# Low halves of the expert products from GpSimd to VectorE, the normalised x kept whole by a ScalarE copy, loops written out

## Chip, cores and metric

One core of one Trainium2 chip. The metric is device time in microseconds of one execution, as the median of the runs; smaller is better.

## What is computed

The input is 2 x 1024 token ids. `h` is [2, 1024, 512].

```python
h = where(text, tok_emb[x], codebook[x - 8000] @ proj_w.T)     # image tokens from 8000 on
# gated linear recurrence on n = layernorm(h)
gates = n @ W_in.T;  gate_x, gate_a = sigmoid(gates[:, :512]), sigmoid(gates[:, 512:])
a = exp(-8 * gate_a * softplus(a_param));  b = sqrt(1 - a**2) * gate_x * n
h += scan(h_t = a_t * h_{t-1} + b_t)                           # along the sequence
# mixture of 8 experts, top 2, on n = layernorm(h)
w = top2(softmax(n @ G));  gated = silu(n @ gate_w.T) * (n @ up_w.T)
h += down(gated * w) + lora_B(w * (n @ lora_A.T))
```

Float32 accuracy is kept on TensorE by splitting each operand into a high half (rounded to float32r) and a low half (the rest), and adding three products: hi*hi, hi*lo, lo*hi (`split_product`, L280 to L283).

## The kernel before, in words

**Tiles.** 2048 tokens are four blocks `b` = 0..3 of 512 tokens; a block is four token tiles `j` of 128. `hidden` holds all 16 token tiles, [128 tokens, 512]. Channel-major data (`xg_hi`, `xg_lo`, `x2_hi`, `x2_lo`, `chan`, `decay`, `mix`) is [128, 4 chunks, 512 tokens].

**Per block**, in the names of the code:
- `embed`: projected latents are added to the gathered text rows; then statistics on VectorE (L769, L773) and the inverse deviation on GpSimd (`inverse_std`, L1200, L1203).
- `norm_1` (VectorE, L796) normalises a tile, `turn_1` (TensorE, L312) turns it into a PSUM bank, `high_1` (ScalarE, L580) makes the high half of x, `low_1` (VectorE, L803) the low half, from the bank.
- `gate(b, m)`, m = 0..7: twelve matmuls of 512 columns each; `gate_tanh` (ScalarE) takes each from PSUM. `whole_x` (GpSimd, L1213, four times) adds high and low half of x into `chan`; `gate_x` (VectorE, L837) multiplies it with the gate. `decays`, `clamp`, `roots`, then `recur` (VectorE L849, and the scan L854) do the recurrence in `chan`.
- `turn_back` (TensorE, L343) turns the scan back, `mix_in` (VectorE, L791) adds it to `hidden`; then `norm_2`, `turn_2`, `high_2`, `low_2` as above, into `x2_hi`, `x2_lo`.
- `router_logits`, 21 small routing steps on VectorE, and `expert(b, c, g)`: eight products of twelve matmuls, one LoRA product, and five `spread` matmuls (L404) that bring the routing weights to the channels. `silu_up` and `weigh` (VectorE, L928 to L943) make the five products in `prod`. `high_prod` (ScalarE, L652) makes the high half in `xg_hi`, and GpSimd (L1226) the low half in `xg_lo`.
- `down_part`: three matmuls for each of five chunks and four token tiles; `finish` (VectorE, L948) adds to `hidden`, and SyncE stores the tile (L274).

**Order of the work.** It is written out by hand, one queue per engine, with semaphores. The loop runs i = 0, 1 (a hardware loop on each engine): `gates(i + 1)` with the `turn_back` and `turn_2` of block i inside it, `experts(i)` with the recurrence of block i + 1 inside it on VectorE, `down(i)` with `turn_1(i + 2)` inside it. After the loop come `gates(3)`, `experts(2)`, `down(2)` (with `turn_back(3)` and `turn_2(3)` inside), `experts(3)`, `down(3)`. A wait in the loop compares a semaphore with a register, and some are followed by an added count (`register_wait_ends`). The loop's end on VectorE:

```
                norm_1(i + 2, 1)
                finish(i, 0)
                finish(i, 1)
                norm_1(i + 2, 2)
                low_1(i + 2, 0)
                norm_1(i + 2, 3)
                low_1(i + 2, 1)
                finish(i, 2)
                low_1(i + 2, 2)
                finish(i, 3)
                low_1(i + 2, 3)
```

`gate(b, 0)` is made in two halves of 256 tokens; the second half waits for all four low tiles of x.

**Setup.** Seven pieces of the expert weights (512 KB each, `ffn_stage`) come in on SyncE's queue (L271) through borrowed buffers. ScalarE makes their high halves (`high_ffn`, L690), VectorE the low halves of pieces 0 to 4 (`low_ffn`, L959), GpSimd of pieces 5 and 6 (L1238). The last piece reuses the buffer of piece 1 and waits until the low halves of pieces 0 and 1 are done. In ScalarE's queue `high_ffn(6)` stands ahead of `gate_tanh(0, 3)`, `decays(0, 0)` and all that follows up to `roots(0)`; in VectorE's queue `low_ffn(3)` stands behind `norm_1(1, 0)`, `norm_1(1, 1)` and `gate_x(0, 1)`, and ahead of `clamp(0, 0)`. A VectorE memset (L1082) of the rows of block 3 stands ahead of `recur(0, 0)`; GpSimd gathers the text rows of blocks 2 and 3 behind it.

Of the kernel before, what the change touches and what calls it, by code (L numbers as in the profile page):

```python
# [55 lines left out]
ROUTE = 21  # L56


def tower_program(nc, ids, tok_emb, codebook, proj, w_in, a_param, router, w_ffn,
                  identity, selector, rank, out):  # L60
    ctx = ExitStack()
    with ctx:
# [28 lines left out]
        chan = sb("chan", [P, KC, BT])  # L91
        decay = sb("decay", [P, KC, BT])
# [39 lines left out]
        wait_carrier = sem("wait_carrier")  # L132
# [68 lines left out]
        x1_ready = sem("x1_ready")  # L201
        rstd1_ready = sem("rstd1_ready")
# [18 lines left out]
        ffn_stage = [chan[:, 2:4, :], prod[:, 0:2, :]]  # L221
        ffn_stage += [hidden[:, t:t + 2, :] for t in range(2 * TT, 4 * TT, 2)]
        ffn_stage += [prod[:, 0:2, :]]
        ffn_stage = [s.rearrange("p c t -> p (c t)") for s in ffn_stage]

        def x1_buffers(b):


            return (x2_hi, x2_lo) if isinstance(b, int) and b == 0 else (xg_hi, xg_lo)

        def turn_1_bank(b, j):

            return rows[j - 2] if isinstance(b, int) and b == 0 and j >= 2 else turn[j % 2]
# [20 lines left out]
        def _(sp):  # L254
# [24 lines left out]
        def _(pe):  # L279
# [67 lines left out]
            def gate(b, m):  # L347
# [3 lines left out]
                if isinstance(b, int) and b == 0:  # L351
# [7 lines left out]
                elif not (isinstance(b, int) and b == 0):  # L359
# [61 lines left out]
            def experts(b, after_gates):  # L421
# [10 lines left out]
                register_wait_ends(pe)  # L432
# [10 lines left out]
                register_wait_ends(pe)  # L443
# [117 lines left out]
            with pe.Fori(0, NB - 2) as i:  # L561
# [15 lines left out]
        def _(act):  # L577
# [6 lines left out]
            def high_1(b, j):  # L584
                high_x(b, j, turn_1_bank(b, j), x1_turned, x1_buffers(b)[0], x1_hi_ready)
# [177 lines left out]
        def _(dve):  # L763
            def statistics(b, j, stats, moments, added, done):

                for t in (j, j + 1):
                    dve.wait_ge(added, TT * b + t + 1)
                    register_wait_ends(dve)
                    dve.bn_stats(stats[:, t, :], hidden[:, TT * b + t, :]).then_inc(done, 1)  # L769
                for t in (j, j + 1):  # L770
                    dve.wait_ge(done, 2 * (TT * b + j) + 1 + t - j)
                    register_wait_ends(dve)
                    dve.bn_aggr(moments[:, t, :], stats[:, t, :]).then_inc(done, 1)  # L773

# [20 lines left out]
            def normalise(b, j, moments, rstd, done):  # L795
                dve.tensor_scalar(normed[:, j % 2, :], hidden[:, TT * b + j, :],  # L796
# [11 lines left out]
            def norm_1(b, j):  # L808
                first = isinstance(b, int) and b == 0
# [10 lines left out]
            def low_1(b, j):  # L820
                low_x(b, j, turn_1_bank(b, j), *x1_buffers(b), x1_hi_ready, x1_lo_ready)
# [123 lines left out]

# [395 lines left out]
```

## Time and profile before

| what | value |
|---|---|
| median of 3 runs | 345.76 us (345.29 to 346.6) |
| span of the profiled execution | 344.6 us, 4309 instructions |
| TensorE busy | 309.6 us, 90% |
| VectorE busy | 229.9 us, 67% |
| ScalarE busy | 129.7 us, 38% |
| GpSimd busy | 124.9 us, 36% |

The profile gives the span from the first to the last instruction, 344.6 us; the profiled execution's own whole time isn't listed beside it, and the median of the runs is 1.2 us above the span. Busy shares say which engine has least room, not who waits; the waits are read from the timelines and from the chain that ended last. A row of a timeline has the start in us from the span's start, the length, the engine, the line, the instruction and, in brackets, the idle time before it and what ended it. Matmuls overlap, so the start of one to the start of the next is what a matmul costs, 0.23 us for 512 columns.

### The profile page before, as it was taken

The page shows a single profiled execution, that of the slowest core. Times are in us where ns is not written, and L with a number is a line of the kernel's source. Part 1 is how long each engine was busy: PE and PEld are TensorE (multiplying, and loading weights), DVE is VectorE, ACT ScalarE, POOL GpSimd, SP SyncE. Part 2 cuts the span into 40 slices and gives each one's busy share as a digit, 9 for nine tenths or more (in the row PEclk, how much of TensorE's full clock was granted, in tenths as well). Part 3 has the DMA queues.
Part 4 walks back from the last instruction along what each step waited for, and adds up shares of the span by engine and source line. Part 5 has one row for each costly group of instructions (what it writes and reads, how often), then busy time and mean ns, then how long its engine had stood idle before and what let it go on. Part 6 is the DMA issues. An engine that isn't in the chain of part 4 may idle for free.

```text
span 344.6 us, 4309 instructions
## 1 busy us (share of the span) xinstructions
PE 309.6 (90%) x1446; PEld 244.2 (71%) x1446; DVE 229.9 (67%) x422; ACT 129.7 (38%) x201; POOL 124.9 (36%) x107
## 2 busy tenths in 40 slices
PE   0577976979799999999799999998899999999996
PEld 0356754858578778888578778886777777877784
DVE  5576889896978996306978995368445997364231
ACT  5133953851471731222572631214365421112210
POOL 6788869857600354002600352008000451001220
PEclk9999898999999999999999999999999999999999
DMA  3275520022000001100000001100000001100002
GB/s 111 82 265 176 201 62 1 7 77 79 0 3 0 0 2 61 61 0 0 0 0 0 0 0 61 63 1 0 0 3 0 0 2 61 61 3 0 0 30 91
DMA packets 6591, 13.47 MB, mean 39 GB/s; under 512 B 1738, under 2 KB 2073, under 8 KB 6576
## 3 DMA queue, kind: packets, MB, share of 16 engines
q1 hardware_dynamic: 4352, 10.05, 8.1%
q0 software_dynamic: 1792, 2.91, 3.1%
q10 hardware_dynamic: 432, 0.33, 0.3%
q8 instruction: 8, 0.13, 0.1%
q14 instruction: 7, 0.06, 0.0%
HBM read 10.90 MB, written 4.19 MB: 44 GB/s over the span
## 4 chain that ended last, share of the span: by engine, by line
PE 65%; DVE 16%; issue 7%; POOL 5%; DMA 1%; ACT 0%; DVEq 0%; POOLq 0%
PE ring L281 14%; PE ring L283 13%; PE ring L282 13%; PE rows L281 5%; PE rows L283 5%; PE rows L282 5%; DVE chan L837 3%; DVE normed L796 3%; PE turn L312 2%; PE ring L404 2%; POOL hidden L1173 2%; POOL rstd L1203 2%; DVE chan L854 1%; PE turn L343 1%; DVE ffn_lo L959 1%
## 5 line engine op out<-in xcount | busy, mean ns | idle before, releaser
L1226 POOL TENSOR_TENSOR xg_lo<-prod,xg_hi 128x512 fp32r<-128x512 f32 x20 | 33.8, 1696 | 85.8 <-ACT xg_hi L652 85.8
L281 PE MATMUL ring<-x_hi,ffn_hi 128*128 128x512 f32 x144 | 58.5, 406 | 0.0
L283 PE MATMUL ring<-x_hi,ffn_lo 128*128 128x512 f32 x144 | 56.3, 391 | 0.0
L282 PE MATMUL ring<-x_lo,ffn_hi 128*128 128x512 f32 x144 | 56.2, 391 | 0.0
L281 PE MATMUL ring<-xg_hi,win_hi 128*128 128x512 f32 (+1 forms) x108 | 41.0, 380 | 0.0
L1200 POOL TENSOR_SCALAR rstd<-moments 128x4 f32<-128x4 f32 (+1 forms) x9 | 2.4, 264 | 104.7 <-DVE moments L773 104.6
L283 PE MATMUL ring<-xg_hi,win_lo 128*128 128x512 f32 (+1 forms) x108 | 39.6, 367 | 0.0
L282 PE MATMUL ring<-xg_lo,win_hi 128*128 128x512 f32 (+1 forms) x108 | 39.6, 366 | 0.0
L281 PEld LDWEIGHTS ring<-x_hi,ffn_hi 128*128 128x128 f32 x144 | 27.0, 188 | 8.2 <-issue 2.9
L796 DVE TENSOR_SCALAR normed<-hidden,moments,rstd 128x512 f32<-128x512 f32 (+1 forms) x32 | 26.2, 839 | 9.0 <-POOL rstd L1203 8.7
L281 PE MATMUL rows<-ffn_hi,xg_hi 128*128 128x512 f32 x80 | 32.2, 403 | 0.0
L283 PEld LDWEIGHTS ring<-x_hi,ffn_lo 128*128 128x128 f32 x144 | 27.0, 188 | 6.1
L283 PE MATMUL rows<-ffn_hi,xg_lo 128*128 128x512 f32 x80 | 31.3, 391 | 0.0
L282 PE MATMUL rows<-ffn_lo,xg_hi 128*128 128x512 f32 x80 | 31.2, 390 | 0.0
L312 PE MATMUL turn<-ident,normed 128*128 128x128 f32 x120 | 18.5, 284 | 13.9 <-DVE normed L796 6.7
L282 PEld LDWEIGHTS ring<-x_lo,ffn_hi 128*128 128x128 f32 x144 | 27.1, 188 | 5.1
L948 DVE TENSOR_TENSOR hidden<-hidden,rows 128x512 f32 (+1 forms) x16 | 10.9, 687 | 26.7 <-PE rows L283 26.7
L312 PEld LDWEIGHTS turn<-ident,normed 128*128 128x128 f32 x120 | 13.5, 143 | 20.4 <-DVE normed L796 8.6
L1173 POOL DMA_INDIRECT latents<-codebook,image_idx x16 | 21.0, 1313 | 5.5 <-issue 4.2
L652 ACT ACTIVATE xg_hi<-prod 128x512 fp32r<-128x512 f32 x20 | 12.5, 631 | 27.7 <-DVE prod L943 27.7
L283 PEld LDWEIGHTS ring<-xg_hi,win_lo 128*128 128x128 f32 x108 | 20.4, 188 | 3.4
L791 DVE TENSOR_TENSOR hidden<-hidden,turn 128x512 f32 (+1 forms) x16 | 10.2, 681 | 18.6 <-PE turn L343 18.6
(147 smaller groups left out, 624.5 us busy)
## 6 DMA issues: line engine op xcount, KB each, us to landing
out<-hidden SPq DMA_DIRECT2D x16, 256.0 KB, 2.0
hidden<-w_ffn SPq DMA_DIRECT2D x4, 512.0 KB, 5.8
decay<-w_in SPq DMA_DIRECT2D x2, 512.0 KB, 4.7
mix<-w_in SPq DMA_DIRECT2D x2, 512.0 KB, 6.8
prod<-w_ffn SPq DMA_DIRECT2D x2, 512.0 KB, 3.6
chan<-w_ffn SPq DMA_DIRECT2D x1, 512.0 KB, 3.7
chan<-proj ACTq DMA_DIRECT2D x1, 256.0 KB, 4.8
latents<-codebook,image_idx POOLq DMA_INDIRECT x16, 2.6
```

The source lines that it names most:

```text
L281: pe.matmul(acc, w_hi, x_hi, start=first, stop=False)
L282: pe.matmul(acc, w_hi, x_lo, start=False, stop=False)
L283: return pe.matmul(acc, w_lo, x_hi, start=False, stop=last)
L312: mm = pe.transpose(bank[:, c * P:(c + 1) * P], normed[:, j % 2, c * P:(c + 1) * P], ident[:, :])
L404: pe.matmul(ring[bank][:, :], select[:, c, :], weights_T, start=True, stop=True).then_inc(spread_done, 1)
L652: act.activation(xg_hi[:, c, :], prod[:, c % 3, :], ACT.Copy)\
L791: dve.tensor_tensor(hidden[:, TT * b + t, :], hidden[:, TT * b + t, :], turn[(t + 1) % 2][:, :], ALU.add).then_inc(mixed, 1)
L796: dve.tensor_scalar(normed[:, j % 2, :], hidden[:, TT * b + j, :], moments[:, j, 0:1], rstd[:, j, :], ALU.subtract, ALU.mult)\
L837: dve.scalar_tensor_tensor(chan[:, c, :], mix[:, c, :], 1.0, chan[:, c, :], ALU.add, ALU.mult).then_inc(gated, 1)
L948: dve.tensor_tensor(hidden[:, TT * b + j, :], hidden[:, TT * b + j, :], rows[j % 2][:, :], ALU.add).then_inc(finished, 1)
L1173: pool.indirect_dma_start(out=dst(j), out_offset=None, in_=table, in_offset=bass.IndirectOffsetOnAxis(ap=idx[:, t:t + 1], axis=0), bounds_ ...
L1226: pool.tensor_tensor(xg_lo[:, c, :], prod[:, c % 3, :], xg_hi[:, c, :].bitcast(F32), ALU.subtract)\
```

## The change

1. `whole_x` moves to ScalarE for blocks 1 to 3: it copies the PSUM bank of `turn_1` once into a new buffer `whole` (float32). `high_1` and `low_1` then read `whole` instead of the bank, `turn_1` waits for the copy instead of for `low_1`, and `gate_x` reads `whole` into `chan`. In the loop two `whole_x` come ahead of two `high_1`. Block 0 stays as it was.
2. The low halves of the products (`low_prod`) go from GpSimd to VectorE, put between the steps of the recurrence.
3. `hidden` has three blocks instead of four, block 3 in the rows of block 0. The memset and the gather of block 3's text rows move on GpSimd into the second pass, behind a wait for the stores of block 0; VectorE's memset of those rows is gone.
4. Pieces 1 to 6 of the expert weights go through other buffers; piece 6 uses that of piece 3 and so waits for four low halves instead of two.
5. The loops are written out, and `register_wait_ends` is gone. GpSimd keeps `inverse_std`, `split_latents` and the gathers.

```diff
-        ffn_stage = [chan[:, 2:4, :], prod[:, 0:2, :]]
-        ffn_stage += [hidden[:, t:t + 2, :] for t in range(2 * TT, 4 * TT, 2)]
-        ffn_stage += [prod[:, 0:2, :]]
+        ffn_stage = [chan[:, 2:4, :], whole[:, 0:2, :], whole[:, 2:4, :]]
+        ffn_stage += [hidden[:, t:t + 2, :] for t in range(2 * TT, 3 * TT, 2)]
+        ffn_stage += [prod[:, 0:2, :], hidden[:, 2 * TT:2 * TT + 2, :]]
...
                 if n == 6:
-                    sp.wait_ge(ffn_lo_dve, 2)
+                    sp.wait_ge(ffn_lo_dve, 4)
...
-                    pe.wait_ge(x1_lo_ready, TT * b + j - 1)
+                    pe.wait_ge(x1_copied, TT * (b - 1) + j - 1)
...
+            def whole_x(b, j):
+                if b == 1 and j == 0:
+                    act.wait_ge(ffn_lo_dve, 3)
+                elif j == 0:
+                    act.wait_ge(gated, KC * b)
+                act.wait_ge(x1_turned, TT * b + j + 1)
+                act.activation(whole[:, :, j * P:(j + 1) * P],
+                               turn[j % 2][:, :].rearrange("p (c t) -> p c t", c=KC),
+                               ACT.Copy).then_inc(x1_copied, 1)
...
-            with act.Fori(0, NB - 2) as i:
+            for i in range(NB - 2):
                 gates(i + 1, True)
                 experts(i, True)
-                for j in range(TT):
+                for j in range(0, TT, 2):
+                    whole_x(i + 2, j)
+                    whole_x(i + 2, j + 1)
                     high_1(i + 2, j)
+                    high_1(i + 2, j + 1)
...
+                    dve.wait_ge(x1_hi_ready, TT * b + j + 1)
+                    dve.tensor_tensor(xg_lo[:, 0:KC, tok], whole[:, :, tok],
+                                      xg_hi[:, 0:KC, tok].bitcast(F32), ALU.subtract)\
+                        .then_inc(x1_lo_ready, 1)
...
+            def low_prod(b, n):
+                c = ORDER[n]
+                dve.wait_ge(prod_hi_ready, GC * b + n + 1)
+                dve.tensor_tensor(xg_lo[:, c, :], prod[:, c % 3, :],
+                                  xg_hi[:, c, :].bitcast(F32), ALU.subtract)\
+                    .then_inc(prod_lo_ready, 1)
...
-            dve.wait_ge(ffn_lo_pool, FW // PIECE - FFN_DVE)
-            dve.memset(hidden[:, 3 * TT:4 * TT, :], 0.0).then_inc(zeroed, 1)
             for c in range(KC):
                 recur(0, c)
...
-            with pool.Fori(0, NB - 2) as i:
+            for i in range(NB - 2):
                 split_latents(i + 2, i)
                 gates(i + 1)
-                experts(i, True)
+                if i == 1:
+                    pool.wait_ge(stored, 16 * TT)
+                    pool.memset(hidden[:, 0:TT, :], 0.0).then_inc(pool_set, 1)
+                    pool.wait_ge(pool_set, 8)
+                    gather_text(3)
+                next_std(i)
```

On VectorE, in `experts(i)` of the first pass, the queue from the second product's mask to the LoRA product read before (L849 and L854 are `recur`, L928 and L932 `silu_up`, L943 `weigh`):

```order
L849 TENSOR_TENSOR chan<-chan,mix 128x512 [waits mix_ready]
L854 SCALAR_TENSOR_TENSOR chan<-decay,carry,chan 128x512 [waits carried,b_ready]
L849 TENSOR_TENSOR chan<-chan,mix 128x512 [waits mix_ready]
L854 SCALAR_TENSOR_TENSOR chan<-decay,carry,chan 128x512 [waits b_ready]
L928 SCALAR_TENSOR_TENSOR prod<-prod,ring 128x512 [waits silu_tanh]
L931 REGISTER_ALU [waits gate_used]
L932 TENSOR_TENSOR prod<-prod,ring 128x512 [waits expert_done]
L942 REGISTER_ALU [waits up_used]
L943 TENSOR_TENSOR prod<-prod,ring 128x512 [waits spread_done]
```

The same place now (L879 and L884 are `recur`, L958 and L962 `silu_up`, L973 `weigh`, L979 `low_prod`):

```order
L879 TENSOR_TENSOR chan<-chan,mix 128x512 [waits mix_ready]
L884 SCALAR_TENSOR_TENSOR chan<-decay,carry,chan 128x512 [waits carried,b_ready]
L979 TENSOR_TENSOR xg_lo<-prod,xg_hi 128x512 [waits prod_hi_ready]
L879 TENSOR_TENSOR chan<-chan,mix 128x512 [waits mix_ready]
L884 SCALAR_TENSOR_TENSOR chan<-decay,carry,chan 128x512 [waits b_ready]
L958 SCALAR_TENSOR_TENSOR prod<-prod,ring 128x512 [waits silu_tanh]
L962 TENSOR_TENSOR prod<-prod,ring 128x512 [waits expert_done,gate_used]
L973 TENSOR_TENSOR prod<-prod,ring 128x512 [waits spread_done,up_used]
```

The first `low_prod`, with its wait for ScalarE's high half, stands between the first and the second chunk of the recurrence, ahead of `silu_up(0, 2)`.

On ScalarE, at the end of the first pass, the queue read before (L580 is `high_1`):

```order
L580 ACTIVATE xg_hi<-turn 128x4x128 [waits x1_turned]
L579 REGISTER_ALU
L580 ACTIVATE xg_hi<-turn 128x4x128 [waits x1_turned]
L579 REGISTER_ALU
L580 ACTIVATE xg_hi<-turn 128x4x128 [waits x1_turned]
L579 REGISTER_ALU
L580 ACTIVATE xg_hi<-turn 128x4x128 [waits x1_turned]
```

The same place now (L596 is `whole_x`, L588 `high_1`), with the first instruction of the next pass:

```order
L596 ACTIVATE whole<-turn 128x4x128 [waits x1_turned,gated]
L596 ACTIVATE whole<-turn 128x4x128 [waits x1_turned]
L588 ACTIVATE xg_hi<-whole 128x4x128 [waits x1_copied] x2
L596 ACTIVATE whole<-turn 128x4x128 [waits x1_turned] x2
L588 ACTIVATE xg_hi<-whole 128x4x128 [waits x1_copied] x2
L618 ACTIVATE mix<-ring 128x512 [waits gate_done,scanned]
```

The high half of token tile 2 now stands behind the copy of tile 3, which waits for `turn_1(2, 3)`, the last thing TensorE does in `down(0)`.

## Rows read from the trace of the kernel before

**Rows 1.** The chain that ended last, whole span, share by engine.
```profile
PE 65%; DVE 16%; issue 7%; POOL 5%; DMA 1%; ACT 0%; DVEq 0%; POOLq 0%
```

**Rows 2.** TensorE in order of time, gates(1): start us, us, line, instruction, count.
```profile
87.98 0.63 PE L312 MATMUL turn<-ident,normed 128*128 128x128 f32 x4
...
89.78 0.48 PE L281 MATMUL ring<-xg_hi,win_hi 128*128 128x512 f32 x1
...
95.28 0.48 PE L304 MATMUL rows<-proj_hi,latent_T 128*128 128x512 f32 x1
```

**Rows 3.** Chain that ended last: eight turning matmuls of turn_1(2,0) and turn_1(2,1).
```profile
134.65 0.87 PE turn L312 x8
```

**Rows 4.** VectorE (in brackets: idle before, releaser) and GpSimd timelines, gates(1).
```profile
86.31 2.94 DVE L796 TENSOR_SCALAR normed<-hidden,moments,rstd 128x512 f32 x2 [1.61 <-POOL rstd L1203]
...
86.26 5.82 POOL L1213 TENSOR_TENSOR chan<-xg_hi,xg_lo 128x512 f32<-128x512 f32 x4
```

**Rows 5.** Timelines of VectorE, ScalarE and TensorE, experts(0) and the start of down(0).
```profile
117.02 0.67 DVE L849 TENSOR_TENSOR chan<-chan,mix 128x512 f32<-128x512 f32 x1
...
118.92 0.66 DVE L928 SCALAR_TENSOR_TENSOR prod<-prod,ring 128x512 f32<-128x512 f32 x1
...
117.59 0.62 ACT L652 ACTIVATE xg_hi<-prod 128x512 fp32r<-128x512 f32 x1
...
120.65 0.39 PE L281 MATMUL ring<-x_hi,ffn_hi 128*128 128x512 f32 x1
...
127.50 0.50 PE L281 MATMUL rows<-ffn_hi,xg_hi 128*128 128x512 f32 x1
```

**Rows 6.** Timelines of ScalarE, VectorE and TensorE, end of the first loop pass.
```profile
135.12 1.09 ACT L580 ACTIVATE xg_hi<-turn 128x512 fp32r<-128x512 f32 x2 [5.33 <-PE turn L312]
...
143.29 0.60 ACT L580 ACTIVATE xg_hi<-turn 128x512 fp32r<-128x512 f32 x1 [3.25 <-PE turn L312]
...
143.92 0.69 DVE L803 TENSOR_TENSOR xg_lo<-turn,xg_hi 128x512 fp32r<-128x512 f32 x1 [0.38 <-ACT xg_hi L580]
...
144.66 0.39 PE L281 MATMUL ring<-xg_hi,win_hi 128*128 128x256 f32 x1
```

**Rows 7.** Timelines of SyncE queue, ScalarE, VectorE and TensorE in the setup.
```profile
43.64 0.34 SPq L271 DMA_DIRECT2D prod<-w_ffn  x1
...
47.28 1.06 ACT L690 ACTIVATE ffn_hi<-prod 128x1024 fp32r<-128x1024 f32 x1 [4.51 <-DMA prod<-w_ffn]
...
49.43 0.80 ACT L615 ACTIVATE decay<-decay,ap_sb 128x512 f32<-128x512 f32 x1
...
54.64 3.41 DVE L959 TENSOR_TENSOR ffn_lo<-hidden,ffn_hi 128x1024 fp32r<-128x1024 f32 x1
...
69.74 0.62 DVE L849 TENSOR_TENSOR chan<-chan,mix 128x512 f32<-128x512 f32 x1
...
77.45 1.09 PE L343 MATMUL turn<-ident,chan 128*128 128x128 f32 x8 [2.42 <-DVE chan L854]
```

**Rows 8.** GpSimd timeline; costliest groups (busy, mean ns); DMA issues (us to landing).
```profile
65.56 1.83 POOL L1278 MEMSET hidden<- 128x2048 f32 x1
...
L1173 POOL DMA_INDIRECT latents<-codebook,image_idx x16 | 21.0, 1313 | 5.5 <-issue 4.2
...
hidden<-tok_emb,text_idx POOLq DMA_INDIRECT x16, 3.2
```

**Rows 9.** VectorE and TensorE timelines, experts(2) and down(2).
```profile
278.44 1.05 DVE L859 TENSOR_TENSOR carry<-chan,keep 128x4 f32<-128x4 f32 x1
...
288.38 1.06 PE L312 MATMUL turn<-ident,normed 128*128 128x128 f32 x8 [0.50 <-DVE normed L796]
```

**Rows 10.** Windows: span, length, busy of PE PEld DVE ACT POOL, PEclk, DMA, GB/s.
```profile
52.00:56.00 4.00, 4.00 (x13) 3.38 (x14) 4.00 (x2) 1.78 (x3) 4.00 (x2) 0.58 0.00 0
...
75.00:80.00 5.00, 2.58 (x17) 2.25 (x16) 4.26 (x7) 0.60 (x1) 2.00 (x2) 1.00 0.23 66
```

**Rows 11.** The chain that ended last, written-out part, a piece inside mix_in(3,0).
```profile
281.35 0.46 issue
```

More of the change, by code:

```diff
@@ L91, in tower_program @@
         chan = sb("chan", [P, KC, BT])
+        whole = sb("whole", [P, KC, BT])
         decay = sb("decay", [P, KC, BT])
@@ L213, in tower_program, with row @@
         ROWS_IN = 16 * TT
+        def row(b, j):
+            return (b % SLOTS) * TT + j
         def piece(n):
@@ L269, in _ @@
                 if n == 6:
-                    sp.wait_ge(ffn_lo_dve, 2)
+                    sp.wait_ge(ffn_lo_dve, 4)
                 sp.dma_start(ffn_stage[n], w_ffn[:, piece(n)]).then_inc(ffn_in[n], 16)
-            with sp.Fori(0, T // P) as t:
+            for t in range(T // P):
                 sp.wait_ge(finished, t + 1)
-                sp.dma_start(out[t], hidden[:, t, :]).then_inc(stored, 16)
+                sp.dma_start(out[t], hidden[:, t % (SLOTS * TT), :]).then_inc(stored, 16)
             sp.wait_ge(stored, 16 * (T // P))
@@ L297, in project @@
             def project(b, j):
-                pe.wait_ge(latent_T_ready, j // 2 + 1 if isinstance(b, int) and b == 0 else b + 2)
+                pe.wait_ge(latent_T_ready, j // 2 + 1 if b == 0 else b + 2)
                 for t in (j, j + 1):
@@ L316, in turn_1 @@
             def turn_1(b, j):
-                if j >= 2 and not (isinstance(b, int) and b == 0):
-                    pe.wait_ge(x1_lo_ready, TT * b + j - 1)
+                if j >= 2 and not (b == 0):
+                    pe.wait_ge(x1_copied, TT * (b - 1) + j - 1)
                 elif j >= 2:
@@ L350, in gate @@
                 x_hi, x_lo = x1_buffers(b)
-                if isinstance(b, int) and b == 0:
+                if b == 0:
                     pe.wait_ge(win_hi_ready, m + 1)
@@ L358, in gate @@
                     pe.wait_ge(tanh_done, 2 * KC * b + m - 3)
-                elif not (isinstance(b, int) and b == 0):
+                elif not (b == 0):
                     pe.wait_ge(tanh_done, 2 * KC * (b - 1) + m + 5)
@@ L600, in gate_tanh @@
             def gate_tanh(b, m):
-                if not (isinstance(b, int) and b == 0):
+                if not (b == 0):
                     act.wait_ge(scanned, KC * (b - 1) + m // 2 + 1)
@@ L739, in _ @@
             gate_tanh(0, 5)
+            whole_x(1, 0)
+            whole_x(1, 1)
             high_1(1, 0)
@@ L743, in _ @@
             gate_tanh(0, 6)
+            whole_x(1, 2)
+            whole_x(1, 3)
             high_1(1, 2)
@@ L795, in normalise @@
             def normalise(b, j, moments, rstd, done):
-                dve.tensor_scalar(normed[:, j % 2, :], hidden[:, TT * b + j, :],
+                dve.tensor_scalar(normed[:, j % 2, :], hidden[:, row(b, j), :],
                                   moments[:, j, 0:1], rstd[:, j, :], ALU.subtract, ALU.mult)\
@@ L808, in norm_1 @@
             def norm_1(b, j):
-                first = isinstance(b, int) and b == 0
+                first = b == 0
                 if first and j in (0, 2):
@@ L1116, in experts @@
                     recur(b + 1, 0)
+                low_prod(b, 0)
+                if recur_next:
                     recur(b + 1, 1)
@@ L1121, in experts @@
                     recur(b + 1, 2)
+                low_prod(b, 1)
                 silu_up(b, 3)
@@ L1125, in experts @@
                     recur(b + 1, 3)
+                low_prod(b, 2)
                 weigh(b, 3)
                 weigh(b, 4)
-            with dve.Fori(0, NB - 2) as i:
+                low_prod(b, 3)
+                low_prod(b, 4)
+            for i in range(NB - 2):
                 gates(i + 1, True)
@@ L1178, in gather_text @@
             def gather_text(b, done=text_in, tiles=range(TT)):
-                gather(b, text_idx, tok_emb, VOCAB, lambda j: hidden[:, TT * b + j, :], done, tiles)
+                gather(b, text_idx, tok_emb, VOCAB, lambda j: hidden[:, row(b, j), :], done, tiles)
             def gather_latents(b, done=latents_in, tiles=range(TT)):
@@ L1265, in _ @@
             pool.wait_ge(small_lo_ready, 1)
-            whole_x(0, 0)
-            whole_x(0, 1)
+            whole_x_0(0)
+            whole_x_0(1)
             pool.wait_ge(pool_set, 6)
@@ L1271, in _ @@
             pool.wait_ge(ffn_lo_dve, 1)
-            whole_x(0, 2)
-            whole_x(0, 3)
+            whole_x_0(2)
+            whole_x_0(3)
             for n in range(FFN_DVE, FW // PIECE):
```

81 lines of the change are left out of this document (36 added, 45 removed).

## The prediction

> **What bounds the kernel now.** I read the chain that ended last first: TensorE carries 65% of it, VectorE 16%, and 7% is called "issue" [rows 1]. So TensorE is the bound for most of the span, and a change to other engines pays only where TensorE waits. I then went through TensorE's timeline for such places. Between the start of the block 1 recurrence and the end there are few: inside each `gates(b)`, around `turn_2`, and once in `down(2)` [rows 9]. In the setup there is one more, at the first `turn_back` [rows 7].
>
> In `gates(1)` the first pair of `turn_2` starts at 87.98 and the next matmul at 89.78; that is the first of the twelve of gate 7, and the projection behind the second pair starts at 95.28 [rows 2]. A pair that waits for nothing costs 0.87 [rows 3]. So the pairs lose 1.80 - 0.87 = 0.9 and 5.50 - 12 x 0.23 - 0.87 = 1.9 us, some 2.7 together with the rounding (0.23 is one 512-column matmul, start to start). The reason stands beside it: GpSimd runs its four `whole_x` for 5.82 us from 86.26, and VectorE's two `normed` take 2.94 us from 86.31 [rows 4], 1.47 each. The Trainium skill, SBUF — State Buffer, section "SBUF: two separate sides", says why: VectorE and GpSimd take a shared port pair as a lock, and the loser blocks for the whole instruction. By that rule, the trace agrees, since each `normed` costs about one `whole_x`, 1.46 us.
>
> **The change, term by term.** Every distance is in the time of the old trace.
>
> *Gates.* Without `whole_x` on GpSimd, VectorE's `normed` are ready 2 us earlier and all that follows on VectorE too; ScalarE's `high_2` then comes straight behind each turn. `gates(1)` gives back 2.7, and I take the same for `gates(3)`: **-2.7** each. Bounds: 1.8 if one pair still waits, 3.0 at most.
>
> *`gates(2)` is different.* GpSimd now clears block 0's rows and gathers block 3's text there, just when the inverse deviation is ready. The memset takes 1.83 [rows 8] and sits where the first `whole_x` sat, so the first `normed` is again late: I give back only 0.2 of the 0.9. Four gathers of 1.31 follow, and the last lands 3.2 after its issue [rows 8]: 86.3 + 1.8 + 0.3 + 3 x 1.3 + 3.2 = 95.5 in block 1's times. TensorE wants `embed`'s first add for `project(3, 2)` at about 95.6, and the add takes 0.7: a wait of 0.6 to 1.2, taken 0.9. Sum of `gates(2)`: -2.7 + 0.7 + 0.9 = **-1.1**; bounds -2.7 and +1.5 (gathers slowed by VectorE's work).
>
> *`experts(0)` and `experts(1)`.* VectorE gets five `low_prod`. No row shows one on VectorE; the nearest is a 512-column subtraction or product, 0.67, of which 0.6 counts start to start [rows 5]. The first waits for ScalarE's high half, which ends at 117.59 + 0.62 = 118.2 [rows 5], while VectorE stands ready at 117.0. So VectorE loses 1.2 + 0.6 there, and `silu_up(0, 2)`, before at 118.92, starts at 120.75 and frees its bank at 121.4. `expert(3, 1)` wanted that bank at 120.65 [rows 5]: TensorE waits 0.8, with the restart 0.9. Behind it VectorE's queue grows by another 0.6 for `low_prod(1)`; `recur(3)` ends and `low_prod(2)` is ready at 130.1. TensorE reaches the third chunk of `down_part(0, 0)` at 127.50 + 6 x 0.23 + 0.9 = 129.8 [rows 5]: 0.3 to 0.4 more. The last two low halves are in time. **+1.3** each. Bounds: 0 (if ScalarE's high half comes before VectorE asks), 2.5 (if all of the lateness is passed on).
>
> *End of the pass.* Before, ScalarE made the high half of tile 3 at 143.29, VectorE's low half started at 143.92, and TensorE began the second half of `gate(2, 0)` at 144.66, as early as its own work allowed [rows 6]. Now ScalarE does three things behind that turn: copy of tile 3, high half of tile 2, high half of tile 3. Two copies end 1.09 from the start, so 0.49 each [rows 6]: high half of tile 2 at 144.4, of tile 3 at 144.9. On VectorE `low_1(2, 2)` starts at 144.4, `finish(0, 3)` at 145.0 and `low_1(2, 3)` at 145.65, done at 146.3. TensorE waits 146.3 - 144.66 = **+1.7**, twice (blocks 2 and 3). Bounds 1.0 and 2.2.
>
> *`experts(2)` and `down(2)`.* Here VectorE's lateness is on the path in full: `mix_in(3)` follows the last `low_prod`, and the deviation, `norm_2` and `turn_2(3, 0)` follow that; TensorE waits for it even now, 0.50 [rows 9]. VectorE is late by 1.1 (first wait) + 5 x 0.6 = 4.1, less 0.7, since the carry product that now takes 1.05 beside GpSimd [rows 9] will take some 0.2. **+3.4**. Bounds 1.5 and 4.5. `experts(3)` has no recurrence, VectorE idles there: 0.
>
> *Setup.* This is the largest term. Before, piece 6 was issued at 43.64, and ScalarE had it at 47.28, 3.6 us later, after idling 4.5 [rows 7]. Now the issue waits for `low_ffn(3)`. That starts at 54.64 on VectorE [rows 7]; its 3.41 were made of GpSimd's subtraction on piece 6, which now can't have begun, so I take 1.2 (twice 0.6) and 55.8. ScalarE gets the piece at 55.8 + 3.6 = 59.5. Behind `high_ffn(6)` stand in its queue, up to `roots`: 13 tanh and copies (5 `gate_tanh`, 4 `whole_x`, 4 `high_1`) at 0.49, 8 exponentials at 0.80 less 0.1 overlap [rows 7], one table load of about 1.3 and the piece itself, 1.0: 6.4 + 5.6 + 1.3 + 1.0 = 14.3. The first root starts at 73.9 and is there at 74.7. `recur(0, 0)` starts then, not at 69.74 as before, and `turn_back(0, 0)` at 82.5, not 77.45 [rows 7]. **+5.1**. VectorE's memset of 1.8 in front of `recur` is gone, but it lay beside this. TensorE's gate 7 and `gates(1)` up to m = 3 end at about 80.5, inside the wait. Bounds: +0.4 (if the piece isn't waited for: four copies for the memset) and +7 (a load of 5.5 us).
>
> *Written-out loops.* One ScalarE table load per pass goes, beside idle time. The register waits cost TensorE nothing I can find: 0, bounds -2 and +1.
>
> **Sum.** 5.1 - 2.7 + 1.3 + 1.7 - 1.1 + 1.3 + 1.7 - 2.7 + 3.4 = +8.0. The span 344.6 becomes 352.6; the median of the runs lies 1.2 above the span, so **353.8 us**, 2.3% slower.
>
> **Rivals.**
> - *The setup wait isn't passed on* (the recurrence of block 0 starts near 70). For it: ScalarE idles a lot there now. Against: everything behind `high_ffn(6)` is in one strict queue. The setup is then +0.4 and the time 349.1.
> - *The queues get lighter by the removed counts* (ends faster). 7% of the span, 24 us, stands as "issue" on the chain [rows 1], mostly between the adds and statistics of a tile, where an added count follows each wait. If half of it were cost of registers and counts, the sum would be 8 - 12 = -4, 341.8. It decides from 9.7 us on, where the kernel is faster than before by over 0.5%. Against it: the same 0.46 piece stands in the written-out part behind the loop [rows 11], which has no registers.
> - *More half-speed stretches.* Between 52 and 56 the granted clock is 0.58 on average [rows 10], that is 0.84 of the time at 1.2 GHz, 1.7 us of matmul lost; it follows waits of TensorE. In the setup the new wait hides such a stretch, but behind the new waits at the end of a pass and in `down(2)` up to three could come, 1.7 each: 357.2 for two. The Trainium skill, TensorE: Matmul & The Clock Gate, section "What's actually happening", says that activity releases a throttle that is otherwise on; by that rule TensorE's waits of 1.7 us or more are candidates. Against it: the clock stayed at full speed from 75 to 80 [rows 10], with the 2.42 us wait ahead of 77.45 [rows 7] in it.
> - *VectorE absorbs the low halves* (expert terms near their lower bounds): 353.8 - 2.6 - 1.9 = 349.3.
>
> **Chances.** Forecast as summed, within 2 us: 0.55. Setup wait not passed on 0.10, expert terms absorbed 0.12, half-speed stretches 0.12, lighter queues 0.06, anything else 0.05. A measurement of this kernel tells 0.5% (1.7 us) from no change. Faster: 0.07, from the lighter queues and a little of the rest. Same needs two of the cheaper cases together: 0.07. Slower: 0.86. The range takes in the cheaper setup or cheaper experts at the low end and two half-speed stretches at the high end: 348.8 to 357.6.
>
> **What would show it.** In the new profile: ScalarE idle for some 16 us ahead of `high_ffn(6)`, `turn_back(0, 0)` near 82.5; no TensorE wait at `turn_2` in blocks 0 and 2, `normed` near 0.5; VectorE waiting about 1.2 for ScalarE at the first `low_prod`, TensorE about 0.9 ahead of `expert(3, 1)`; TensorE waiting about 1.7 inside `gate(2, 0)` and `gate(3, 0)`; `turn_2(3, 0)` 3.4 later against `experts(2)`. The forecast is wrong if `turn_back(0, 0)` comes before 79, or if the loop's pass gets shorter by more than 2 us.

## The result, and the profile after

The changed kernel takes **353.23 us** (median of 4 runs, 353.19 to 353.3) against 345.52 for the kernel before beside it (4 runs, 345.05 to 346.6): a ratio of 1.0208, 95% interval 1.0184 to 1.0232. It is 2.1% slower; the forecast was 353.8 and the range 348.8 to 357.6. The profiled execution spans 351.4 us, 6.8 more than the one of before.

The first row below is the busy time of the changed kernel, the second the chain that ended last, by engine.

```profile
PE 310.1 (88%) x1446; PEld 244.6 (70%) x1446; DVE 226.0 (64%) x441; ACT 132.4 (38%) x212; POOL 73.7 (21%) x76
...
PE 58%; DVE 16%; ACT 9%; issue 6%; POOL 6%; DMA 3%; POOLq 0%; DVEq 0%; ACTq 0%
```

GpSimd lost 51 us of work and VectorE did not become busier, since its own operations got shorter beside an idle GpSimd. The time rose all the same, and what rose with it is in the chain: ScalarE 9% and DMA 3%, where [rows 1] had 0% and 1%. A wait for a transfer and the work behind it have come onto the path.

**Setup.** Timelines of the changed kernel, in the order in which one row hands on to the next.

```profile
52.88 1.21 DVE L996 TENSOR_TENSOR ffn_lo<-hidden,ffn_hi 128x1024 fp32r<-128x1024 f32 x1
...
54.12 0.33 SPq L271 DMA_DIRECT2D hidden<-w_ffn  x1
...
57.59 1.06 ACT L703 ACTIVATE ffn_hi<-hidden 128x1024 fp32r<-128x1024 f32 x1 [15.10 <-DMA hidden<-w_ffn]
...
62.05 1.11 PE L312 MATMUL turn<-ident,normed 128*128 128x128 f32 x4 [8.40 <-ACT whole L596]
...
65.07 0.78 PE L281 MATMUL ring<-x_hi,win_hi 128*128 128x512 f32 x1
...
66.44 2.46 DVE L873 TENSOR_SCALAR mix<-mix 128x512 f32<-128x512 f32 x1
...
66.79 1.82 POOL L1306 MEMSET hidden<- 128x2048 f32 x1
...
70.05 0.68 DVE L866 SCALAR_TENSOR_TENSOR chan<-mix,chan 128x512 f32<-128x512 f32 x1
...
70.23 0.60 ACT L618 ACTIVATE decay<-ring 128x512 f32<-128x512 f32 x1 [1.41 <-PE ring L283]
...
73.70 2.57 ACT L636 ACTIVATE mix<-mix,quarter 128x512 f32<-128x512 f32 x4
...
82.74 0.66 PE L343 MATMUL turn<-ident,chan 128*128 128x128 f32 x4 [1.49 <-DVE chan L884]
```

The fourth low half (`low_ffn(3)`) ends, SyncE issues piece 6, and ScalarE, idle for 15.10 us, has it 3.47 after the issue. In [rows 7] it had waited 4.51. `turn_back(0, 0)` comes at 82.74, where [rows 7] has 77.45: 5.3 later. The next rows are windows of the changed kernel, columns as in [rows 10].

```profile
52.00:56.00 4.00, 1.65 (x8) 1.00 (x6) 2.09 (x2) 0.00 (x0) 0.41 (x1) 1.00 0.21 39
56.00:60.00 4.00, 0.00 (x0) 0.00 (x0) 0.13 (x1) 2.40 (x4) 1.27 (x1) 0.50 0.23 92
60.00:64.00 4.00, 1.11 (x4) 0.71 (x4) 2.78 (x4) 4.00 (x8) 3.24 (x3) 0.50 0.02 3
64.00:70.00 6.00, 5.67 (x16) 4.68 (x17) 6.00 (x7) 4.82 (x9) 4.90 (x4) 0.53 0.03 7
```

TensorE idles for 8.40 us and comes back at a granted clock of 0.50, that is 1.2 GHz. Gate 7 of block 0, from 65.07 on, is made almost wholly at that clock: the window from 64 to 70 shows 0.53.

**The loop.** Timelines of the changed kernel: `gates(1)`, `experts(0)`, end of the pass, `gates(2)`, `down(2)`.

```profile
91.25 1.00 DVE L814 TENSOR_SCALAR normed<-hidden,moments,rstd 128x512 f32<-128x512 f32 x2 [1.49 <-POOL rstd L1241]
...
93.25 1.03 PE L312 MATMUL turn<-ident,normed 128*128 128x128 f32 x8
...
120.75 0.69 DVE L979 TENSOR_TENSOR xg_lo<-prod,xg_hi 128x512 fp32r<-128x512 f32 x1 [1.06 <-ACT xg_hi L665]
...
124.00 0.50 PE L281 MATMUL ring<-x_hi,ffn_hi 128*128 128x512 f32 x1 [0.69 <-DVE prod L958]
...
147.33 1.14 ACT L588 ACTIVATE xg_hi<-whole 128x512 fp32r<-128x512 f32 x2
...
149.20 0.69 DVE L844 TENSOR_TENSOR xg_lo<-whole,xg_hi 128x512 fp32r<-128x512 f32 x1
...
149.94 0.39 PE L281 MATMUL ring<-xg_hi,win_hi 128*128 128x256 f32 x1 [1.70 <-DVE xg_lo L844]
...
168.01 1.81 POOL L1314 MEMSET hidden<- 128x2048 f32 x1
...
168.09 2.46 DVE L814 TENSOR_SCALAR normed<-hidden,moments,rstd 128x512 f32<-128x512 f32 x2 [1.47 <-POOL rstd L1241]
...
178.37 1.28 DVE L801 TENSOR_TENSOR hidden<-hidden,rows 128x512 f32<-128x512 f32 x2 [1.80 <-DMA hidden<-tok_emb,text_idx]
...
295.32 1.06 PE L312 MATMUL turn<-ident,normed 128*128 128x128 f32 x8 [0.63 <-DVE normed L814]
```

The two `normed` take 1.00 where [rows 4] had 2.94, and the turns come in one row of eight without a wait. The first `low_prod` waits 1.06 for ScalarE's high half, and TensorE 0.69 for `silu_up`. At the end of the pass TensorE waits 1.70 for `low_1`. In `gates(2)` the memset makes the two `normed` long again, and `embed` waits 1.80 for the text rows.

TensorE's marks, each stretch from one of its own instructions to another (`turn_back(b, 0)`, `turn_logits(b)`, first matmul of `down(b)`), in both profiled executions:

| stretch | before | after | measured | forecast |
|---|---|---|---|---|
| start to `turn_back(0, 0)` | 77.45 | 82.74 | +5.3 | +5.1 |
| `gates(1)` | 24.55 | 21.76 | -2.8 | -2.7 |
| `experts(0)` | 25.50 | 26.50 | +1.0 | +1.3 |
| `down(0)` and first part of `gate(2, .)` | 26.90 | 28.65 | +1.75 | +1.7 |
| `gates(2)` | 24.46 | 23.49 | -1.0 | -1.1 |
| `experts(1)` | 25.49 | 26.48 | +1.0 | +1.3 |
| `down(1)` and first part of `gate(3, .)` | 21.44 | 23.23 | +1.8 | +1.7 |
| `gates(3)` | 27.81 | 24.63 | -3.2 | -2.7 |
| `experts(2)` and `down(2)` | 48.28 | 51.35 | +3.1 | +3.4 |
| the rest | 42.72 | 42.57 | -0.15 | 0 |

They add to +6.8. One correction belongs to the first row. In the profiled execution of before the granted clock was 0.93 from 28 to 36 us and 0.86 from 36 to 44; after, it was 1.00 in both windows. The windows of before, columns as in [rows 10]:

```profile
28.00:36.00 8.00, 5.99 (x30) 4.71 (x29) 5.47 (x5) 2.49 (x3) 7.30 (x7) 0.93 0.69 247
36.00:44.00 8.00, 8.00 (x32) 6.40 (x31) 6.64 (x14) 6.76 (x9) 6.21 (x6) 0.86 0.36 137
```

The experiments below have executions of either kind, and they fall into two pairs that agree:

| setup of | 28 to 36, 36 to 44 us | `turn_back(0, 0)` |
|---|---|---|
| before, profiled execution | 0.93, 0.86 | 77.45 |
| the changed kernel (run e6_late_low0) | 0.87, 0.91 | 84.22 |
| before (run e4_before_unrolled) | 1.00, 1.00 | 75.96 |
| the changed kernel | 1.00, 1.00 | 82.74 |

Like with like, the setup costs **+6.8** both times, not 5.3. With it the terms add to 8.3, and the lowest runs of the two kernels lie 353.19 - 345.05 = 8.1 apart. The medians differ by 7.7, as the runs of before hold executions of both kinds.

### The profile page after: what moved, and what is told of

It is laid out like the page before. It is cut to its first block, busy times and chain, and to the rows that moved or that the text cites. A ratio compares the mean times of both kernels' runs of the same rounds, so it can differ in the third digit from the quotient of the medians.

```text
span 351.4 us, 3898 instructions
## 1 busy us (share of the span) xinstructions
PE 310.1 (88%) x1446; PEld 244.6 (70%) x1446; DVE 226.0 (64%) x441; ACT 132.4 (38%) x212; POOL 73.7 (21%) x76
## 4 chain that ended last, share of the span: by engine, by line
PE 58%; DVE 16%; ACT 9%; issue 6%; POOL 6%; DMA 3%; POOLq 0%; DVEq 0%; ACTq 0%
PE ring L281 12%; PE ring L282 11%; PE ring L283 11%; PE rows L281 5%; PE rows L283 5%; PE rows L282 5%; PE turn L312 3%; ACT mix L636 2%; POOL hidden L1214 2%; DVE chan L884 2%; DVE chan L879 2%; DVE stats L788 2%; ACT L636 1%; POOL latents L1214 1%; PE turn L343 1%
## 5 line engine op out<-in xcount | busy, mean ns | idle before, releaser
L312 PEld LDWEIGHTS turn<-ident,normed 128*128 128x128 f32 x120 | 15.0, 151 | 19.1 <-ACT whole L596 8.8
L814 DVE TENSOR_SCALAR normed<-hidden,moments,rstd 128x512 f32<-128x512 f32 x32 | 20.6, 664 | 9.7 <-POOL rstd L1241 8.5
L281 PEld LDWEIGHTS ring<-xg_hi,win_hi 128*128 128x128 f32 x108 | 20.4, 189 | 6.7 <-DVE xg_lo L844 3.8
L282 PEld LDWEIGHTS ring<-xg_lo,win_hi 128*128 128x128 f32 x108 | 20.4, 189 | 2.8
L809 DVE TENSOR_TENSOR hidden<-hidden,turn 128x512 f32<-128x512 f32 x16 | 10.2, 681 | 18.7 <-PE turn L343 18.7
L985 DVE TENSOR_TENSOR hidden<-hidden,rows 128x512 f32<-128x512 f32 x16 | 10.9, 686 | 15.9 <-PE rows L283 15.8
```

The source lines that it names most:

```text
L281: pe.matmul(acc, w_hi, x_hi, start=first, stop=False)
L282: pe.matmul(acc, w_hi, x_lo, start=False, stop=False)
L312: mm = pe.transpose(bank[:, c * P:(c + 1) * P], normed[:, j % 2, c * P:(c + 1) * P], ident[:, :])
L809: dve.tensor_tensor(hidden[:, row(b, t), :], hidden[:, row(b, t), :], turn[(t + 1) % 2][:, :], ALU.add).then_inc(mixed, 1)
L814: dve.tensor_scalar(normed[:, j % 2, :], hidden[:, row(b, j), :], moments[:, j, 0:1], rstd[:, j, :], ALU.subtract, ALU.mult)\
L985: dve.tensor_tensor(hidden[:, row(b, j), :], hidden[:, row(b, j), :], rows[j % 2][:, :], ALU.add).then_inc(finished, 1)
```

## The experiments

Kernel before was timed beside each: 345.72 us for e2, e4, e5 and e7 (23 runs), 346.49 for e3, e6, e8 and e10 (11 runs), 346.58 for e9 (7 runs). Line numbers in the diffs are left out.

### e7: the kernel before, with the new wait alone

```diff
                 if n == 6:
-                    sp.wait_ge(ffn_lo_dve, 2)
+                    sp.wait_ge(ffn_lo_dve, 4)
```

> The kernel before with one number changed: the load of piece 6 waits for four low halves instead of two. Theory (everything behind high_ffn(6) in ScalarE's queue shifts): ScalarE idles ahead of high_ffn(6) for 16 us instead of 4.5, the recurrence of block 0 starts 2.8 us later than before (there are no four copies of x in the queue, and VectorE's memset lies in the wait), and the time is 348.3 us (347.3 to 350). Rival (the setup's loss comes from the copies of x or from written-out code, and the wait is hidden): within 0.5 us of before, 345.5.

Measured: 351.33 us (349.39 to 352.23), ratio 1.015, interval 1.0119 to 1.0181. One constant brings most of the loss, and more than the 347.3 to 350 that I expected. Timelines of this kernel:

```profile
59.28 1.06 ACT L690 ACTIVATE ffn_hi<-prod 128x1024 fp32r<-128x1024 f32 x1 [16.68 <-DMA prod<-w_ffn]
...
64.46 2.17 PE L312 MATMUL turn<-ident,normed 128*128 128x128 f32 x8 [7.74 <-DVE xg_lo L803]
66.28 0.78 PE L281 MATMUL ring<-x_hi,win_hi 128*128 128x512 f32 x1
...
70.45 0.60 ACT L605 ACTIVATE decay<-ring 128x512 f32<-128x512 f32 x1 [1.65 <-PE ring L283]
...
82.45 0.77 PE L343 MATMUL turn<-ident,chan 128*128 128x128 f32 x5 [0.98 <-DVE chan L854]
```

The piece arrives where I had put it (59.5). What I had left out follows: the wait also holds `high_1(1, 0)` and `high_1(1, 1)` in ScalarE's queue, through them `turn_1(1, 2)` on TensorE, which idles for 7.74 us. It then makes the two turns and the first half of gate 7 at half clock (twelve matmuls from 66.28 to 70.25, 3.97 us instead of 12 x 0.23 = 2.8), and ScalarE, its queue empty, waits 1.65 for that gate. This execution has the early half-speed stretch too (0.91 and 0.88), so it stands beside 77.45: the wait alone costs 5.0, and the rest of the change adds 84.22 - 82.45 = 1.8 in the setup. Four copies of 0.49 in the same queue would be 2.0, but see e8 for what else is there.

### e5: the changed kernel, pieces through other buffers

```diff
-        ffn_stage = [chan[:, 2:4, :], whole[:, 0:2, :], whole[:, 2:4, :]]
+        ffn_stage = [prod[:, 0:2, :], whole[:, 0:2, :], whole[:, 2:4, :]]
...
-        ffn_stage += [prod[:, 0:2, :], hidden[:, 2 * TT:2 * TT + 2, :]]
+        ffn_stage += [chan[:, 2:4, :], prod[:, 0:2, :]]
...
-                    sp.wait_ge(ffn_lo_dve, 4)
+                    sp.wait_ge(ffn_lo_dve, 1)
...
-            pool.wait_ge(ffn_lo_dve, 1)
+            low_ffn(FFN_DVE)
+            pool.wait_ge(ffn_lo_pool, 1)
...
-            for n in range(FFN_DVE, FW // PIECE):
-                low_ffn(n)
+            low_ffn(FFN_DVE + 1)
```

> The changed kernel with the wait of piece 6 taken away by other buffers (piece 0 and 6 in prod, 5 in chan, so that piece 6 waits for one low half; GpSimd makes the low half of piece 5 ahead of the last two whole_x of block 0). Theory: ScalarE no longer idles for 15 us, the recurrence of block 0 starts at about 68, the first turn_back at 75.5 to 77, and the time is 346.4 us (345.3 to 348). Rival (the setup's loss is mostly something else): above 350.

Measured: 344.84 us (344.65 to 346.3, 12 runs), ratio 0.9982, interval 0.9966 to 0.9998. That is below the range that I expected (345.3 to 348). Piece 6 now reuses the buffer of piece 0 and waits for one low half; ScalarE has it at 42.59 without a wait, right behind piece 5. `turn_back(0, 0)`:

```profile
74.26 0.98 PE L343 MATMUL turn<-ident,chan 128*128 128x128 f32 x7 [1.34 <-DVE chan L884]
```

That is 8.5 before the changed kernel's, and 1.7 before the kernel before's with the same clock (75.96, in e4 below). By the rows, nearly all of the 1.7 is VectorE's memset, which change 3 took out. Rows of e4, where it stands ahead of the recurrence, and of e5, where it is gone:

```profile
65.99 2.57 ACT L623 ACTIVATE mix<-mix,quarter 128x512 f32<-128x512 f32 x4
66.56 1.76 DVE L1082 MEMSET hidden<- 128x2048 f32 x1 [0.37 <-issue]
68.25 0.62 DVE L849 TENSOR_TENSOR chan<-chan,mix 128x512 f32<-128x512 f32 x1
...
65.73 2.56 ACT L636 ACTIVATE mix<-mix,quarter 128x512 f32<-128x512 f32 x4
66.49 0.69 DVE L879 TENSOR_TENSOR chan<-chan,mix 128x512 f32<-128x512 f32 x1 [2.25 <-ACT mix L636]
```

The roots start at nearly the same time, so without the wait the copies of x cost the setup nothing that shows; `recur(0, 0)` starts 1.76 earlier. With the wait this gain doesn't show: in e7, which keeps the memset, it ends at 74.49, before the first root is there. So the 8.5 are the 6.8 and this 1.7, and with them back the whole change is level with the kernel before. The edit also exchanges buffers and the order of GpSimd's work, so the 8.5 are not the price of the wait alone; that is e7.

### e4: the kernel before, loops written out

```diff
-            with pe.Fori(0, NB - 2) as i:
+            for i in range(NB - 2):
```

(the same for SyncE's store loop and the loops of ScalarE, VectorE and GpSimd; the added counts stay)

> The kernel before with the five loops written out and nothing else. Theory: nothing measurable, 345.5 us (345.0 to 346.0), ScalarE has one table load less. Rival (register waits and counts were on the path): 343 or less. Second rival (code of straight lines is fetched slower): above 346.5.

Measured: 345.27 us (344.39 to 346.23, 12 runs), ratio 0.9983, interval 0.9962 to 1.0004. No change that can be told; the loops themselves explain neither gain nor loss. The counts were not removed alone, so the forecast's rival is only half tried here. Its other half is read from the profile: the two aggregates of a pair take 0.30 without the count and 0.41 with it, and "issue" keeps 6% of the chain where [rows 1] has 7%.

### e2: the changed kernel, product low halves back on GpSimd

```diff
-                low_prod(b, 0)
...
+            def products(b):
+                for n, c in enumerate(ORDER):
+                    pool.wait_ge(prod_hi_ready, GC * b + n + 1)
+                    pool.tensor_tensor(xg_lo[:, c, :], prod[:, c % 3, :],
+                                       xg_hi[:, c, :].bitcast(F32), ALU.subtract)\
+                        .then_inc(prod_lo_ready, 1)
...
```

> The changed kernel with the low halves of the products back on GpSimd, all else as changed. Theory: the waits ahead of expert(3, 1) go (1.0 us in each of three blocks), mix_in(3) is early again, and the stretch from the last routing of block 2 to that of block 3 gets its 3.1 us back: 348.1 us (347.2 to 349.3). Rival (these waits come from ScalarE, whose queue has the copies of x): less than 2 us gained, above 351.2.

Measured: 348.14 us (347.87 to 349.24), ratio 1.008, interval 1.0054 to 1.0106. GpSimd's first low half, and the first matmul of `down(0)`:

```profile
120.86 1.87 POOL L1251 TENSOR_TENSOR xg_lo<-prod,xg_hi 128x512 fp32r<-128x512 f32 x1 [2.62 <-ACT xg_hi L665]
...
130.06 0.50 PE L281 MATMUL rows<-ffn_hi,xg_hi 128*128 128x512 f32 x1
```

GpSimd needs 1.87 and more for what VectorE does in 0.69, and the kernel is 5.1 us faster for it: VectorE's queue is rid of them, and in this trace TensorE never waits for one on GpSimd, which idles 2.62 us ahead of it. `experts(0)` takes 25.49 again, `experts(1)` too, and `experts(2)` with `down(2)` 48.03 instead of 51.35: 1.0 + 1.0 + 3.3 = 5.3.

### e6: the changed kernel, first low half behind `silu_up(b, 2)`

```diff
-                low_prod(b, 0)
                 if recur_next:
                     recur(b + 1, 1)
                 silu_up(b, 2)
+                low_prod(b, 0)
```

> The changed kernel with only the first low_prod moved on VectorE, from behind recur(0) to behind silu_up(2). Theory (VectorE's wait for ScalarE's high half sits ahead of the bank that TensorE wants): the wait ahead of expert(3, 1) goes in three blocks (0.7 to 1.0 each), and in block 2 turn_2(3) comes 1.1 us earlier, in all 350.4 us (349.6 to 351.3). Rival (the length of VectorE's queue is what costs, whatever the order): under 1 us gained, above 352.2.

Measured: 351.68 us (350.6 to 351.86), ratio 1.0146, interval 1.0116 to 1.0177. The median lies above the range that I expected (349.6 to 351.3). It is 1.5 less than the changed kernel's, but four of its six runs lie between 351.67 and 351.86, among them the profiled one, and that one has the half-speed stretch ahead of 44 us that the changed kernel's has not; lowest against lowest it is 2.6. In the trace both experts come to 25.49 (-1.0 each), `down(0)` gets 0.4 longer, and `experts(2)` with `down(2)` 50.18 (-1.2). So the first wait for ScalarE was the whole of the expert terms, and a third of that of block 2. The rest there, 1.9 against the kernel before, goes in e2, where the five subtractions leave VectorE; here TensorE's wait ahead of `turn_2(3, 0)` stays:

```profile
293.97 1.06 PE L312 MATMUL turn<-ident,normed 128*128 128x128 f32 x8 [0.67 <-DVE normed L814]
```

### e3: the changed kernel, copies and high halves one tile at a time

```diff
-                for j in range(0, TT, 2):
+                for j in range(TT):
                     whole_x(i + 2, j)
-                    whole_x(i + 2, j + 1)
                     high_1(i + 2, j)
-                    high_1(i + 2, j + 1)
```

> The changed kernel with ScalarE's copies and high halves at the end of a loop pass one tile at a time (copy, high half, copy, high half) instead of in pairs. Theory (TensorE's 1.7 us wait inside gate(2, 0) and gate(3, 0) is the queue behind the last turn): the last low half is ready 1.1 to 1.2 us earlier, the wait shrinks to 0.5 to 0.6, twice: 350.9 us (350.2 to 351.8). Rival (the low halves now read two SBUF operands and are late for that): no gain, 353.2.

Measured: 351.33 us (351.21 to 352.62), ratio 1.0156, interval 1.0126 to 1.0187. As expected. The two ends of a pass are 1.05 and 1.03 shorter, and what is left of the wait is one copy and its passing on:

```profile
149.04 0.38 PE L281 MATMUL ring<-xg_hi,win_hi 128*128 128x256 f32 x1 [0.65 <-DVE xg_lo L842]
```

### e8: the changed kernel, block 3's text gathered ahead of `gates(2)`

```diff
                 split_latents(i + 2, i)
-                gates(i + 1)
                 if i == 1:
...
+                gates(i + 1)
                 next_std(i)
```

> The changed kernel with the memset and the gather of block 3's text rows on GpSimd ahead of the second pass's inverse deviation instead of behind it. Theory: gates(2) gets back what gates(1) got: the 1.2 us wait ahead of project(3, 2) and the late normed go, 351.3 us (350.7 to 352.2). Rival (GpSimd's gathers slow VectorE wherever they stand): no gain.

Measured: 351.67 us (351.51 to 352.98), ratio 1.0166, interval 1.0136 to 1.0197. `gates(2)` takes 21.69 instead of 23.49, -1.8, as `gates(1)` does. GpSimd and ScalarE timelines of this kernel:

```profile
151.49 1.81 POOL L1313 MEMSET hidden<- 128x2048 f32 x1 [31.15 <-DMA out<-hidden]
...
69.27 0.60 ACT L618 ACTIVATE decay<-ring 128x512 f32<-128x512 f32 x1 [0.31 <-PE ring L283]
70.97 0.81 ACT L625 ACTIVATE mix<-decay,ap_sb 128x512 f32<-128x512 f32 x1 [1.10 <-DVE chan L866]
...
73.81 2.56 ACT L636 ACTIVATE mix<-mix,quarter 128x512 f32<-128x512 f32 x4
```

The memset had the time since the stores of block 0 ended. The three ScalarE rows tell something on the setup, which this kernel has unchanged. Here the clock rose early, gate 7 was there 0.96 before that of the changed kernel, and still the roots began at the same time (73.81 against 73.70): ScalarE waited instead for `gate_x(0, 3)`, VectorE's. VectorE has no gap there, and one of its operations, `clamp(0, 1)`, takes 2.46 as in the changed kernel (0.41 alone), beside GpSimd's memset of block 2's rows. So in the changed kernel two things end together: gate 7 at half clock at 70.2, and `gate_x(0, 3)` behind the blocked clamp at 70.7. In e7 only the first was late.

### e9 and e10: the mended kernel, low halves on VectorE or on GpSimd

Both take the edits of e5, e3 and e8. e9 adds that of e6, e10 that of e2.

> All undone costs together: buffers without the wait of piece 6, low halves of the products on GpSimd, single tiles at the end of a pass, the early gather; what is left of the change is the copy of x on ScalarE. Theory (the terms add up): 353.2 - 8.4 - 5.1 - 2.3 - 1.8 = 335.6 us (334.5 to 337.5). Rival (some of the waits hide each other, and an earlier one uncovers a later one): 338.5 or more.

> The same as e10_all_pool (weight pieces 5 and 6 through chan and prod, so piece 6 waits for one low half; copies and high halves one tile at a time at the end of a pass; block 3's rows cleared and gathered ahead of gates), but the low halves of the products stay on VectorE, with the first one behind silu_up(2). Theory (what is left of the placement is VectorE's 0.6 us per low half, on the path only where the recurrence and the deviation of block 3 follow in down(2), about 1.9 us, and about 0.4 us in down(0)): 335.4 + 2.3 = 337.7, range 337.0 to 338.6. Rival (VectorE has room once the setup, the copies and the gathers are mended, the low halves cost nothing): 335.4, no slower than e10. Rival (the 1.5 us that e6_late_low0 gained is all that there is of the 5.1 us that e2_prod_pool gained): 339.0 or more.

Measured: e10 **335.42 us** (335.19 to 336.46, 6 runs), ratio 0.970, interval 0.967 to 0.9729. e9 338.43 us (337.93 to 339.06, 4 runs), ratio 0.9771, interval 0.9738 to 0.9803. Chain shares of e10, and two of its TensorE rows:

```profile
PE 74%; DVE 12%; POOL 5%; issue 5%; ACT 2%; DMA 2%; POOLq 0%; DVEq 0%; ACTq 0%
...
74.09 1.09 PE L343 MATMUL turn<-ident,chan 128*128 128x128 f32 x8 [1.36 <-DVE chan L882]
...
277.30 0.95 PE L312 MATMUL turn<-ident,normed 128*128 128x128 f32 x7 [0.17 <-DVE normed L812]
```

The single gains of e5, e3, e8 and e2, 8.5 + 2.1 + 1.8 + 5.3 = 17.7 by their traces, predict 335.5 from 353.2, and 335.4 came: they lie one behind the other on one path. TensorE holds 74% of the chain. e10 beats the kernel before by 3.0%, with the changed kernel's main idea in it (x copied once by ScalarE). The medians of e9 and e10 differ by 3.0, the lowest runs by 2.7; in the traces 0.4 lie in `down(0)` and 2.2 in `experts(2)` with `down(2)` (50.18 against 47.99), as in e6. So e9 lies at the upper end of what I expected, and the low halves don't come free on VectorE even where all else is mended.

## Why the prediction was right, and where it was not

The time and the side were right, and most terms within 0.4 us; the largest term was not, and part of the nearness is luck. The forecast had a span of 352.6 and put the time 1.2 above it; the span came out at 351.4 and the time 1.8 above it (353.21 for the profiled execution). The 1.2 set the median of both kinds of execution beside a span of the longer kind: executions of the kernel before with a span of 344.6 took 346.49 to 347.38, not 345.76. The two misses, 1.2 and 0.6, go against each other.

- **Setup, +5.1, was mis-sized: +6.8 like with like.** The mechanism held to the row (issue behind `low_ffn(3)`, ScalarE idle 15.1, landing 3.47 after the issue). Two steps failed. The sum of 14.3 us from the piece to the first root took ScalarE as never idle behind the piece; it was 16.1 in the changed kernel and 14.6 in e7, which has no copies and for which the same sum gives 12.3. And the sentence "In the setup the new wait hides such a stretch" was wrong: the wait brought a half-speed stretch and put it on the path, as `turn_1(1, 2)` hangs on ScalarE's queue. That +5.1 stands so near the 5.3 between the two profiles is luck: the execution of before had a half-speed stretch of 1.5 us which the new one lacked, so `low_ffn(3)` stood at 52.88, where the forecast took 54.64 for its start. The piece came 1.9 earlier than forecast (57.59, not 59.5), and the stretch behind it was 1.8 longer. One more part, GpSimd's memset of block 2 beside `clamp(0, 1)`, was not in the forecast. Which of this and the half-speed gate the changed kernel would have to lose, and how much of the 1.8 beyond e7 is the copies, no run tells.
- **Gates, -2.7 each:** -2.8 and -3.2, inside the bounds but for 0.2 of the second. e2, e3 and e8 show the same 21.8 us for `gates(1)`, wherever the product low halves are. No run puts `whole_x` back alone; that it is the cause rests on the traces, where `normed` falls from 2.94 to 1.00 and the waits ahead of `turn_2` are gone.
- **`gates(2)`, -1.1:** -1.0, and from the two causes named: e8 removes both and gets 1.8.
- **`experts(0)`, `experts(1)`, +1.3 each:** +1.0. The wait ahead of `expert(3, 1)` was 0.69, not 0.9; the 0.3 to 0.4 at the third chunk of `down(0)` didn't appear. e6 shows the cause to be the wait for ScalarE.
- **End of the pass, +1.7 each:** +1.75 and +1.8, with TensorE's wait at 1.70. e3 removes the part that pairing makes.
- **`experts(2)` and `down(2)`, +3.4:** +3.1. e6 and e2 split it: 1.2 for the first wait, some 2 for the subtractions.
- **Written-out loops, 0:** e4, no change. ScalarE has one table load fewer in all, not one per pass. The rival that the queues get lighter falls with it as far as the loops go; TensorE's stretches that hold no other edit (the rest, from block 3's logits on) differ by 0.15.
- **Rival of more half-speed stretches:** the places that I named for it, the waits of 1.70 at the end of a pass, did not bring one; the clock stayed at 1.00 behind them. The place that I excluded did.
- **Rival of VectorE absorbing the low halves:** the three terms were 1.0, 1.0 and 3.1, far from their lower bounds of 0, 0 and 1.5.
- **Rival of the setup wait not passed on:** e5 and e7 both speak against it, by 8.5 and 5.0 us.

The change is thus not one thing. `gates(1)` and `gates(3)` gain 2.8 and 3.2 us with `whole_x` gone from GpSimd; the borrowed buffer in the setup, the paired copies, the late gather and VectorE's subtractions each give part of it back.

## What to carry to other kernels

When buffers are reassigned, follow each reuse to the semaphore that frees it, and then walk every engine's queue behind the transfer, not only that of the engine that receives it: a wait of 16.7 us on a half-idle engine cost 5.0 us in e7, through TensorE and its clock. An engine that is slow but idle may be the right place for work that nobody waits for soon: 1.87 us on GpSimd was cheaper than 0.6 us in VectorE's queue ahead of the next block's deviation. And before two profiles are subtracted, compare their granted clock by windows; 1.5 us of this difference belonged to the execution, not to the kernel.

## What the hardware showed that I had not expected

A GpSimd memset blocks VectorE too. `clamp` takes 2.46 beside the memset of 1.82 at 66.79, and 0.41 without (at 70.65 in the same trace); the two `normed` of `gates(2)` take 2.46 beside that of 1.81 at 168.01, and 1.00 without. Of VectorE's other operations the subtraction at 64.10 ran its usual 0.68 beside a gather. The Trainium skill, SBUF — State Buffer, section "SBUF: two separate sides", has the shared pair held for the whole instruction by whoever starts first. On the whole instruction the trace agrees: `clamp` ends 0.29 after the memset, and the first of the two `normed` (2.01 long) 0.28 after it. On who starts first it does not: `clamp`'s row begins 0.35 before that of the memset, and it was `clamp` that waited.

TensorE was at 1.2 GHz after 8.40 us of idling and stayed there for ten of the twelve matmuls of gate 7, which took 4.96 us (65.07 to 70.03) instead of 2.8. The Trainium skill, TensorE: Matmul & The Clock Gate, section "What's actually happening", says that the throttled state is the default and activity lifts it; the trace agrees (0.50 from 56 to 64, 1.00 from 70 on). Behind the waits of 1.70 the clock did not fall.
